# The feed-forward's columns among the next batch's score tiles, its first scores among the outputs, and joint logarithms

## The edit

With another batch ahead, the feed-forward is issued a column at a time: the first column after the next batch's values, the second after the splat products, the last two after the input transposes. VectorE gates one column instead of two at once, and makes the first column's parts between the last maxima. The scan work of slot 6 now stands behind the output sums. The next batch's first pair of scores and its exponential are issued after the second output transpose and copy. In the last batch only the gate's shape differs. The sigmoid's denominator and the scan's lie side by side, the one is added in VectorE's cap, and ScalarE takes one logarithm and one exponential over both; GpSimd's multiply waits for that.

```diff
-        sig = sb("sig", [P, 2, T])
         eu = sb("eu", [P, 2, T])
-        den = sb("den", [P, 2, T])
+        den_sig = sb("den_sig", [P, 2, 2, T])
+        den, sig = den_sig[:, :, 0, :], den_sig[:, :, 1, :]
...
-                        pool.wait_ge(sig_inv, item.n_x + 1)
+                        pool.wait_ge(inv_done, item.n + 1)
...
+            def first_scores(b):
+                pe.wait_ge(max_moved, 16 * (b * G + 1))
+                scores_turned(b, 0, 0)
...
-            def feed_forward(b):
-                us = [take_unit("ffn", b, i) for i in range(NT // 2)]
-                for i in range(NT):
+            def feed_forward(b, parts_of=range(NT)):
+                uses = [unit_use("ffn", b, i) for i in range(NT // 2)]
+                us = [(use.mem, use.full) for use in uses]
+                if parts_of[0] == 0:
+                    for use in uses:
+                        least(pe, use.free, use.before)
+                for i in parts_of:
                     pe.wait_ge(h2_lo, b * NT + i + 1)
                     h_hi, h_lo = parts[:, 2 * (i % 2)], parts[:, 2 * (i % 2) + 1]
...
-                        if s == 0:
-                            pe.wait_ge(max_moved, 16 * (b * G + g + 1))
-                        scores_turned(b, g, s)
+                        if b == 0 and now == 0:
+                            first_scores(0)
+                        if now:
+                            if s == 0:
+                                pe.wait_ge(max_moved, 16 * (b * G + g + 1))
+                            scores_turned(b, g, s)
...
                    project_out(b, next_tile)
                     turn_keys(b + 1)
                     project_v(b + 1, 1, lambda n: next_tile(NT * NT + n))
+                    feed_forward(b, range(0, 1))
                     turn_maxima(b, G + 1)
                     splat_values(b + 1)
+                    feed_forward(b, range(1, 2))
+                    for k in range(4, ENDING):
+                        turn_inputs(slot_of(b, S_ALL + k))
+                    feed_forward(b, range(2, NT))
+                    turn_out(b, 0)
+                    turn_out(b, 1)
+                    first_scores(b + 1)
+                    turn_out(b, 2)
+                    turn_out(b, 3)
+                    turn_inputs(slot_of(b + 1, 0))
                 else:
                     project_out(b)
-                for k in range(4, ENDING):
-                    turn_inputs(slot_of(b, S_ALL + k))
-                feed_forward(b)
-                for o in range(NT):
-                    turn_out(b, o)
-                turn_inputs(slot_of(b + 1, 0))
+                    feed_forward(b)
+                    for o in range(NT):
+                        turn_out(b, o)
...
-                    nc.scalar.activation(sig[:, s], sig[:, s], ACT.Ln, bias=1.0).then_inc(sig_logged, 1)
                 act.wait_ge(den_done, n + 1)
-                nc.scalar.activation(den[:, k], den[:, k], ACT.Ln).then_inc(den_logged, 1)
-                if not item.second:
-                    act.wait_ge(sig_logged, n_x + 1)
-                    nc.scalar.activation(sig[:, s], sig[:, s], ACT.Exp, scale=-1.0).then_inc(sig_inv, 1)
+                both = den[:, k] if item.second else den_sig[:, k]
+                nc.scalar.activation(both, both, ACT.Ln).then_inc(den_logged, 1)
                 act.wait_ge(den_logged, n + 1)
-                nc.scalar.activation(den[:, k], den[:, k], ACT.Exp, scale=-1.0).then_inc(inv_done, 1)
+                nc.scalar.activation(both, both, ACT.Exp, scale=-1.0).then_inc(inv_done, 1)
...
+            def score_exps(b, g, s):
+
+                now = g * STEPS + s
+                use = unit_use("scores", b, now)
+                act.wait_ge(use.full, use.before + 1)
+                least(act, mixed, b * S_ALL + now - 1)
+                nc.scalar.activation(probs[:, slot(g, s)], use.mem[:], ACT.Exp, scale=SCALE).then_inc(use.free, 1)
+
             def body(b):
                 ahead = b < B - 1
                 for g in range(G):
                     for s in range(STEPS):
                         now = g * STEPS + s
-                        use = unit_use("scores", b, now)
-                        act.wait_ge(use.full, use.before + 1)
-                        least(act, mixed, b * S_ALL + now - 1)
-                        nc.scalar.activation(probs[:, slot(g, s)], use.mem[:], ACT.Exp, scale=SCALE).then_inc(use.free, 1)
+                        if now or b == 0:
+                            score_exps(b, g, s)
...
+                    if ahead and o == 1:
+                        score_exps(b + 1, 0, 0)
...
-                    nc.vector.tensor_scalar(sig[:, s], sig[:, s], SIG_CAP, None, ALU.min).then_inc(sig_capped, 1)
+                    nc.vector.tensor_scalar(sig[:, s], sig[:, s], SIG_CAP, 1.0, ALU.min, ALU.add).then_inc(sig_capped, 1)
...
-            def gated_parts(b, i, moved):
-
-                n, r = b * NT + i, ratio_of(b)
-                h_hi, h_lo = parts[:, 2 * (i % 2)], parts[:, 2 * (i % 2) + 1]
-                if i % 2 == 0:
-                    dve.wait_ge(sig2_done, b * (NT // 2) + (i // 2 + 1))
-                    nc.vector.tensor_tensor(r[:, i:i + 2], r[:, i:i + 2], sig2[:, i // 2], ALU.mult).then_inc(h2_done, 1)
-                    dve.wait_ge(h2_done, b * (NT // 2) + (i // 2 + 1))
+            def gate_column(b, i):
+
+                r, half = ratio_of(b), i // 2
+                dve.wait_ge(sig2_done, b * (NT // 2) + half + 1)
+                nc.vector.tensor_tensor(r[:, i], r[:, i], sig2[:, half, i % 2], ALU.mult).then_inc(h2_done, 1)
+
+            def gated_high(b, i, moved):
+
                 if i == 0:
                     for q in range(HG):
                         dve.wait_ge(stacked[q], moved * (16 * 3))
                 if i >= 2:
                     dve.wait_ge(h2_used, b * (NT - 2) + i - 1)
-                nc.vector.tensor_copy(h_hi, r[:, i]).then_inc(h2_hi, 1)
-                dve.wait_ge(h2_hi, n + 1)
-                nc.vector.tensor_tensor(h_lo, r[:, i], h_hi.bitcast(F32), ALU.subtract).then_inc(h2_lo, 1)
+                dve.wait_ge(h2_done, b * NT + i + 1)
+                nc.vector.tensor_copy(parts[:, 2 * (i % 2)], ratio_of(b)[:, i]).then_inc(h2_hi, 1)
+
+            def gated_low(b, i):
+
+                h_hi, h_lo = parts[:, 2 * (i % 2)], parts[:, 2 * (i % 2) + 1]
+                dve.wait_ge(h2_hi, b * NT + i + 1)
+                nc.vector.tensor_tensor(h_lo, ratio_of(b)[:, i], h_hi.bitcast(F32), ALU.subtract).then_inc(h2_lo, 1)
+
+            def gated_parts(b, i, moved):
+
+                gated_high(b, i, moved)
+                gated_low(b, i)
+
+            def add_outputs(b):
+
+                for o in range(NT):
+                    use = unit_use("ffn", b, o // 2)
+                    dve.wait_ge(use.full, use.before + 1)
+                    nc.vector.scalar_tensor_tensor(out=x1[:, o, :], in0=use.mem[:, o % 2, :], scalar=alpha_col[:, o:o + 1],
+                                                   in1=x1[:, o, :], op0=ALU.mult, op1=ALU.add).then_inc(out_sum, 1)
+                    if o % 2:
+                        dve.wait_ge(out_sum, b * NT + o + 1)
+                        dve.sem_inc(use.free, 1)
 
             def body(b):
                 ahead = b < B - 1
@@ -1531,34 +1576,40 @@
                     while len(tiles) > SM_N // 2:
                         tile()
                     slot_passed(ends[4], tile)
-                    while tiles:
+                    gate_column(b, 0)
+                    for n in range(SM_N // 2 + 1, SM_N):
                         tile()
+                        if n == 10:
+                            gated_high(b, 0, moved)
+                        if n == 11:
+                            gated_low(b, 0)
+                        if n == 13:
+                            gate_column(b, 1)
+                    gated_parts(b, 1, moved)
+                    gate_column(b, 2)
                     negate_max(b, G + 1)
+                    gated_parts(b, 2, moved)
+                    splat_values(b + 1)
+                    gate_column(b, 3)
+                    slot_passed(ends[5])
+                    gated_parts(b, 3, moved)
+                    divide_queries(b + 1)
+                    add_outputs(b)
+                    slot_passed(ends[6])
                 else:
                     for k in ends[1:5]:
                         slot_passed(k)
                     cap_gate(b, 0)
-                gated_parts(b, 0, moved)
-                if ahead:
-                    splat_values(b + 1)
-                gated_parts(b, 1, moved)
-                if ahead:
-                    divide_queries(b + 1)
-                else:
+                    gate_column(b, 0)
+                    gate_column(b, 1)
+                    gated_parts(b, 0, moved)
+                    gated_parts(b, 1, moved)
                     cap_gate(b, 1)
-                gated_parts(b, 2, moved)
-                if ahead:
```

(20 more changed lines are left out.)

## What the kernel has to compute

```python
def cond(r, k, v, w, u, time_emb):            # k = v = fside, r = the layer's x
    tf = sigmoid(sum(time_emb))               # one per batch
    decay = exp(-exp(w)) * (0.5 + 0.5 * tf)
    ek = exp(min(k, 30)); ekv = ek * v
    nf, df = scan(a * decay + ekv), scan(b * decay + ek)          # forward
    nb, db = the same, backward
    euk = exp(min(u + k, 30))
    num, den = nf + nb - ekv + euk * v, df + db - ek + euk
    return sigmoid(r) * (num / max(den, 1e-8)) * (0.8 + 0.2 * tf)

def attn(h):
    q, k, v = heads(h @ Wq), heads(h @ Wk), heads(h @ Wv)
    std = softmax(q @ k.T / sqrt(32)) @ v
    w = (affinities(q) * amplitudes) @ affinities(k).T            # 8 splats a head
    dgsa = (w / (sum(w) + 1e-8)) @ v
    return (1 - blend) * (std @ Wo) + blend * (dgsa @ Wo)

x = x + attn(cond(x, fside, fside, w1, u1, cond_512))
x = x + ffn(cond(x, fside, fside, w2, u2, cond_512))              # sign(W) * mean|W| per output, + bias
```

## Where the time went without the edit

| | before |
|---|---|
| median of 3 runs | 782.11 us (781.97 to 782.74) |
| the profiled execution | 780.95 us, span 779.2 us |
| PE busy | 665.8 us (85%) |
| DVE busy | 591.3 us (76%) |
| ACT busy | 426.2 us (55%) |
| POOL busy | 90.3 us (12%) |
| PE, feed-forward products (L770) | 25.9 us in 64, 405 ns mean |
| DVE, row maxima (L1434) | 171.6 us in 256, 685 ns mean |
| mean granted TensorE clock | 0.972 of full |

### Profiler output for the unedited kernel

How to read it: one execution, slowest core, us unless ns; L and a number is a source line. 1 busy time by engine, 2 the same in 40 slices (tenths; PEclk the granted TensorE clock), 3 DMA queues, 4 the chain that set the end, 5 groups by cost and what they waited for, 6 DMA issues and landing times. The chain is left out here.

```text
span 779.2 us, 8644 instructions
## 1 busy us (share of the span) xinstructions
PE 665.8 (85%) x2970; PEld 292.3 (38%) x2970; DVE 591.3 (76%) x846; ACT 426.2 (55%) x611; POOL 90.3 (12%) x75
## 2 busy tenths in 40 slices
PE   2367988898989997899989997899988997898996
PEld 1134443233433455243433454233433354233244
DVE  3898888897768779887877788887877788575633
ACT  3456554556554554866554553866564453744633
POOL 3142211100000111210000111110000010000000
PEclk9988989799999999999999999999999999999999
DMA  9411350124030501243130410242140410323011
GB/s 252 168 37 45 81 122 15 40 56 109 28 85 25 136 27 29 68 95 97 39 82 28 124 39 15 82 95 64 32 95 15 109 40 5 83 50 81 1 41 54
DMA packets 64475, 52.39 MB, mean 67 GB/s; under 512 B 8240, under 2 KB 49456, under 8 KB 64432
## 3 DMA queue, kind: packets, MB, share of 16 engines
q1 hardware_dynamic: 53728, 47.37, 23.5%
q10 hardware_dynamic: 10704, 4.47, 2.3%
HBM read 22.33 MB, written 4.19 MB: 34 GB/s over the span
## 5 line engine op out<-in xcount | busy, mean ns | idle before, releaser
L1434 DVE TENSOR_REDUCE maxima<-scratch 128x1 f32<-128x512 f32 x256 | 171.6, 685 | 63.3 <-PE scratch L686 59.8
L1117 ACT ACTIVATE probs<-unit 128x1024 f32<-128x1024 f32 x128 | 130.1, 1020 | 135.6 <-PE unit L703 123.0
L686 PE MATMUL scratch<-stack 96*128 96x512 f32 x256 | 144.0, 576 | 16.7 <-DVE maxima L1434 11.9
L719 PE MATMUL mix_v<-probs,v_sb 128*32 128x512 f32 x512 | 139.1, 624 | 9.9 <-ACT probs L1117 8.9
L722 PE MATMUL mix_s<-probs,sum_w 128*32 128x512 f32 x512 | 139.0, 624 | 0.0
L562 POOL TENSOR_TENSOR num<-num,kt_sb 128x512 f32<-128x512 f32 x32 | 49.7, 1552 | 564.5 <-DVE num L1296 564.5
L703 PE MATMUL unit<-stack 97*128 97x512 f32 x256 | 93.7, 450 | 6.1 <-ACT v_sb L1054 2.6
L686 PEld LDWEIGHTS scratch<-stack 96*128 96x128 f32 x256 | 48.3, 190 | 123.9 <-issue 63.2
L703 PEld LDWEIGHTS unit<-stack 97*128 97x128 f32 x256 | 44.3, 194 | 58.6 <-issue 40.0
L635 PE MATMUL unit<-wv_sb,h_all 128*128 128x512 f32 x128 | 65.4, 609 | 0.0
L623 PE MATMUL unit<-h_all,wq_sb 128*128 128x512 f32 x104 | 55.4, 614 | 4.7 <-ACT x L1037 3.2
(11 more groups left out here) (191 smaller groups left out, 1009.7 us busy)
## 6 DMA issues: line engine op xcount, KB each, us to landing
stack<-parts SPq DMA_DIRECT2D x192, 128.0 KB, 2.4
f_in<-in_fside_BxSxS SPq DMA_DIRECT2D x32, 256.0 KB, 3.0
x_in<-in_x SPq DMA_DIRECT2D x16, 256.0 KB, 3.6
x_res<-in_x SPq DMA_DIRECT2D x16, 256.0 KB, 2.8
out<-x ACTq DMA_DIRECT2D x16, 256.0 KB, 2.4
wq_sb<-in_L_attn_Wq SPq DMA_DIRECT2D x1, 1024.0 KB, 6.3
wk_sb<-in_L_attn_Wk SPq DMA_DIRECT2D x1, 1024.0 KB, 8.1
ratio<-in_L_ffn_weight SPq DMA_DIRECT2D x1, 1024.0 KB, 9.2
```

The lines of the kernel that those rows point to most:

```text
L686: nc.tensor.matmul(dst[:], head[:, 0, P * t:P * t + P], head[:, 1, :], start=True, stop=True).then_inc(full, 1)
L719: nc.tensor.matmul(mix_v[64 * pr + D * j:64 * pr + D * j + D, :], v_sb[:, t, D * h:D * h + D], probs[:, slot(g, s), j, :], start=(t == 0), ...
L1117: nc.scalar.activation(probs[:, slot(g, s)], use.mem[:], ACT.Exp, scale=SCALE).then_inc(use.free, 1)
L1434: nc.vector.tensor_reduce(maxima[:, g % 2, i:i + 1], use.mem[:], AX.X, ALU.max).then_inc(use.free, 1)
```

## Forecast, written ahead of the run

VectorE was taken as the engine TensorE waits for at three batch boundaries. Second pair 4.2 us earlier, mixing 0.4, less crowded maxima: 4.0 each; 782.1 - 12 + 0.8 (prologue) = 771.0 us, 8 in 10 between 765.5 and 777.5.

## On the chip

Change in run time: -1.3%.

The changed kernel takes 771.59 us (median of 4 runs, 770.14 to 774.99) against 782.42 us (median of 4, 781.97 to 784.28). The ratio is 0.9867, with a 95% interval of 0.9835 to 0.9900: 10.8 us faster.

What follows compares the result with a forecast made beforehand.

Steps and rivals of the forecast that it cites:

- the first kept its length, as forecast: Boundary, TensorE's 0.88 us wait for the last score maximum: stays, as the feed-forward needs ScalarE's copied values (about 293.4).
- The gaps between the maxima: Boundary, VectorE's 0.4 us gaps between sixteen maxima: take first column's gate, its parts and second gate, about 2.3 us.
- the crowded maxima: Boundary, VectorE's sixteen row maxima: crowding costs about the mixing's 0.4 us plus a little, leaving 4.0 us per boundary.
- The scan work behind the output sums: Boundary, VectorE's postponed scan work, some 2.5 us: falls where no maxima are wanted; no gain counted.
- The walk to the second pair of scores: Boundary, new order from column one: second pair of next-batch scores starts near 309.1 instead of 313.29, 4.2 us earlier.
- the term for the first scores among the outputs: Boundary, output copies: first scores and their exponential hide them, after products ending near 304.4 instead of 307.4.
- the 0.4 us forecast for a mixing that finds its exponential done: Next batch's mixing: no longer waits for its exponential, 0.4 us gained per boundary.
- The joint logarithms: ScalarE saves little; sigmoid's inverse reaches GpSimd and quotient about 0.8 us later; may cost 0.8 us once, at the prologue.
- the forecast of 4.0 us: Each of three boundaries: 4.0 us gained, from 4.2 earlier second pair and 0.4 mixing less crowded maxima; 12 in all.
- The way to the other side: Next batch: VectorE's later scans and query quotients lose more than the 4 us gained; near 785 us; slower 0.04.

## Looking back

### Why the prediction was right in the total, and wrong in three of its parts

**What made the gain.** The kernel went from 782.42 to 771.59 us, and the forecast was 771.0. The main cause is the staging of the feed-forward by columns: with it alone, separate logarithms and the first scores in their old place, the kernel took 772.62 us, ratio 0.9866 against 0.9867 for the whole change. The boundary between two batches (here from the scores of step 31 of one to those of step 8 of the next, the second of three, at the full clock in all kernels) took 79.46 us with it, where before it took 83.07. VectorE was the fuller engine there (21.01 us busy of 24, TensorE 17.86), and TensorE stood still for it at four places: 0.9 us for the last maximum, 1.1 for kv_m (the masked splat product), 1.9 for the fourth gated column, 1.3 for the output sums. VectorE's work is nearly the same afterwards (588.0 against 591.3 us in all). It is done at other times. Of the four waits the first kept its length, as forecast, since the feed-forward has to wait for ScalarE's copy of the values (0.9 us after the change too; the copy ended at 294.46 us and the first product started at 294.57).

**The gaps between the maxima.** I expected VectorE to fit the first column's gate, its parts and the second gate, some 2.3 us, into the 0.4 us gaps between the sixteen row maxima. It does: its idle time among them fell from 4.2 to 2.1 us. With this work put back behind the maxima and all else of the columns as in the change, TensorE waited 2.8 us for the first column's parts, and the boundary kept 1.75 of 3.61 us. That kernel took 782.85 us against 783.39 before, less of a gain than 1.75 us a boundary would give, and why is open. I had also taken off some 0.6 us for the crowded maxima. With the columns alone TensorE's sixteen score tiles took 20.10 us from the start of the first to that of the last, against 20.15 before: the crowding costs nothing. This is the first step that failed, a cost that isn't there.

**The scan work behind the output sums.** I had counted it only as postponed to where no maxima are wanted, and gave it no gain. It was worth more. With it back ahead of the sums the kernel took 776.69 us (ratio 0.9924), and the second boundary kept 1.89 us: 1.7 us of the 3.6 come from this one exchange. The Trainium skill, in "Perfetto Trace Analysis", section "Optimization Strategies", says to optimize the engine that blocks the critical path when the matmul engine stands idle waiting for it; the trace agrees, with 2.0 us of wait for the sums against 0.3. Part of the 1.7 us is time that VectorE lost beside GpSimd: ahead of the sums the three instructions took 2.5 us, behind them 1.4.

**The walk to the second pair of scores.** I predicted 309.1 us for it, 4.2 earlier than 313.29. It came at 311.76, about 2.1 us earlier once the 0.62 us of the first batch are taken off, and 2.4 and 3.1 us at the other two boundaries. The second and main step that failed is the term for the first scores among the outputs: the sum has 3.0 us for the end of the feed-forward's products and so 1.2 more for the early scores, which were to hide the output copies. They hide nothing. With this part alone the second boundary was 0.06 us shorter and the kernel took 786.03 us; on top of the columns it gave 0.12 us. The second pair came 0.7 us later for it, and the 0.4 us forecast for a mixing that finds its exponential done came out as 0.8, so the two cancel. The output copies follow each other at 1.04 us (a 0.59 us copy and 0.45 us of wait around the store's issue), and the exponential of 1.02 us goes in among them, while the input transposes wait for the third copy's scratch bank: 1.7 us in all in the changed kernel, where the columns alone have 0.7. The second pair stands behind those transposes.

**The joint logarithms.** I expected up to 0.8 us of loss in the prologue and none at the boundaries. This is the third step that failed. Beside the columns and first scores they cost 0.8 us at the second boundary (80.13 against 79.34 us): VectorE waited 1.67 us instead of 1.13 for ScalarE's squares, which stood behind the joint exponential, and TensorE then 1.06 us instead of 0.15 for a maximum. At the third boundary both kernels took 76.01 us. Alone, on the kernel before, the joint logarithms made 779.15 us, ratio 0.9961 (0.9922 to 1.0000), and a boundary 0.5 us shorter, for a reason that wasn't looked for. The sign is open and the size is below 1 us a boundary. In the prologue nothing can be told: the first scores started at 102.68 us against 104.20, but kernels with the prologue of the one before ranged from 102.77 to 105.65.

**Why the total still came out.** At the second boundary the forecast of 4.0 us was the columns' 3.0 less 0.6 and the early scores' 1.2 plus 0.4. Measured are 3.6 for the columns and 0.1 for the early scores, which would be near to it, less 0.8 for the joint logarithms: 2.9 us. Three times 2.9 is 8.8 us, where 12 were forecast and the medians differ by 10.8 (7.8 to 12.9 by the interval). So the staging by columns was understood, but that the median fell within 0.6 us of the forecast is luck in part. In the profiled executions the three boundaries saved 2.3, 2.9 and 2.9 us, together the 8.1 us by which the spans differ. The first of them has a stretch of 3.4 us at the lower clock only after the change, the third only before it.

**The way to the other side.** VectorE's later scans and quotients paying the gain back during the next batch didn't happen. From step 8 to step 24 of a batch the shift against the kernel before stayed constant: in the kernel with the columns alone -5.02 us at step 8 of the third batch (503.72 against 508.74), and the same at step 24.

### What to carry to other kernels

Where one engine waits for another in a crowded stretch, look for the second engine's short regular gaps just ahead of it: here, filling the 0.4 us gaps between row maxima cost nothing and was worth 1.9 us of the 3.6 us gained at a boundary. Then ask which of its instructions nobody waits for yet, and put them behind those that somebody does. Issuing a consumer earlier was worth 0.1 us here, because the next thing on its own path waited for the engine that the early work occupied; look at the place of the early work in both engines' queues, not only in its own.

### What the runs showed of the hardware

**A VectorE instruction that starts beside a GpSimd one can last until that one has ended.** In the kernel before, the 128x512 cap of the scan's denominator (a tensor-scalar on one input in SBUF) took 1.40 us where it stood ahead of the output sums, while GpSimd was multiplying. Moved behind them it took 0.43 us. The row of 475.81 is another instruction of the same shape, the maximum with 1e-8, beside a GpSimd addition. From VectorE's timeline of the kernel before, and then of the kernel with the columns alone:

```profile
482.93 1.40 DVE L1348 TENSOR_SCALAR den<-den 128x512 f32<-128x512 f32 x1
```
```profile
475.81 1.40 DVE L1343 TENSOR_SCALAR den<-den 128x512 f32<-128x512 f32 x1
...
483.39 0.43 DVE L1368 TENSOR_SCALAR den<-den 128x512 f32<-128x512 f32 x1
```

In the trace of the kernel before, all 16 tensor-scalars of this shape in SBUF that started inside a GpSimd tensor instruction took 1.37 to 1.53 us and ended 0.28 to 0.29 us after it; the 80 others took 0.41 to 0.48 us. The row maxima, which read PSUM, took 0.67 to 0.69 us beside GpSimd as elsewhere. The Trainium skill, in "SBUF — State Buffer", section "SBUF: two separate sides", says that VectorE and GpSimd share a port pair which, for some kinds of VectorE instruction, the one that started first holds to its end while the other is blocked. These times agree with it. A busy time in the profile holds such a blocking: in the 24 us at the boundary before the change two such instructions of 1.39 and 1.41 us lie among VectorE's 21 us.

**The place of low-clock stretches moves the time by as much as a part of this change.** The kernel with the first scores alone has the same instructions as the one before up to the end of the first batch, yet that batch's last step started at 252.07 us in one profiled execution and at 248.59 in the other. Of the 3.5 us, 3.0 arose between step 0 and step 16, where both had about as much time at the lower clock (20.5 and 19.6 us), but at other places. One step there took 6.19 us instead of 4.65: it holds a stretch at the lower clock (163.3 to 166.7 us) that the other execution lacks there. Over 16 runs the kernel before ranged from 779.85 us, at a mean granted clock of 0.976, to 787.59 us at 0.959. A part worth 0.5 us a boundary can't be seen in such medians, and was read from stretches of equal work at full clock.
